# Places of a scatter packed three to a register word, loaded between score products

## The diff under test

The places of three chunks (ten bits each) are put into one 32-bit word: ScalarE copies the places, ScalarE scales the third of each group, and VectorE joins the three with a multiply-add and an OR. TensorE's sequencer no longer loads seven registers once a step. It loads one word at a time, behind every second score product, into six registers in turn, and takes the place of each chunk out of the word with remainder, subtraction, multiplication and division, all by powers of two. The doubling of the place and the offset of the first bank move into the address of the product.

```diff
+PACK, FIELD = 3, 10
+HELD = 6
+NPACK = -(-NCH // PACK)
+PLACE_MAX = 256 * (WBANKS - 1) + NT // 2 * (SUP - 1)
...
                 for st in range(NG):
+                    if st == 1:
+                        dve.wait_ge(S_["places_out"], 2)
+                        link(V.scalar_tensor_tensor(place_low[0:1, 0:NPACK], place_one[0:1, :, 1], float(1 << FIELD),
+                                                    place_one[0:1, :, 0], ALU.mult, ALU.add))
+                        V.tensor_tensor(place_row[0:1, 0:NPACK], place_low[0:1, 0:NPACK], place_top[0:1, 0:NPACK],
+                                        ALU.bitwise_or).then_inc(S_["places_made"], 1)
...
-            A(place_row[0:1, :], bank[5][0:1, 0:NG * KG], ACT.Copy, scale=2.0).then_inc(S_["places_made"], 1)
+            A(place_one[0:1], bank[5][0:1, 0:PACK * NPACK].rearrange("p (k i) -> p k i", i=PACK), ACT.Copy)\
+                .then_inc(S_["places_out"], 1)
+            A(place_top[0:1, 0:NPACK],
+              bank[5][0:1, 0:PACK * NPACK].rearrange("p (k i) -> p i k", i=PACK)[:, PACK - 1, :], ACT.Copy,
+              scale=float(1 << FIELD * (PACK - 1))).then_inc(S_["places_out"], 1)
...
-                place = [[pe.alloc_register(f"place{h}_{i}") for i in range(KG)] for h in range(2)]
-
-                def scores(st):
-
-                    g = NG - 1 - st
+                held = [pe.alloc_register(f"place{i}") for i in range(HELD)]
+
+                def load_places(k):
+                    pe.load(held[k % HELD], place_row[0:1, k:k + 1])
+
+                rest = [None, None]
+
+                def place(c):
+
+                    i = c % PACK
+                    if i == PACK - 1 or rest[0] is None:
+                        rest[:] = pe.snap(held[c // PACK % HELD], min_val=0, max_val=(1 << FIELD * PACK) - 1), 0
+                        if i < PACK - 1:
+                            rest[0] = pe.snap(rest[0] % (1 << FIELD * (i + 1)))
+                    else:
+                        rest[0] = pe.snap(rest[0] - rest[1] * (1 << FIELD * (i + 1)))\
+                            .with_bounds(min_val=0, max_val=(1 << FIELD * (i + 1)) - 1)
+                    rest[1] = (pe.snap(rest[0] // (1 << FIELD * i)) if i else rest[0])\
+                        .with_bounds(min_val=0, max_val=PLACE_MAX)
+                    return rest[1]
+
+                def scores(st, packs=()):
+
+                    g, packs = NG - 1 - st, list(packs)
...
                         ins = T.matmul(score[st % 2][:, k:k + P], feat_rows[:, q % FBUFS, f:f + P], line16[:],
                                        start=True, stop=True)
+                        if packs and c % KG % 2 == 0:
+                            load_places(packs.pop(0))
...
                 pe.wait_ge(S_["places_made"], 1)
-                pe.load(place[0][0:NCH - KG * (NG - 1)], place_row[0:1, KG * (NG - 1):NCH])
                 for st in range(NG):
...
+                    packs = [k for k in range(NPACK - 1, -1, -1)
+                               if KG * g <= min(PACK * k + PACK, NCH) - 1 < KG * g + n]
                     if st + AHEAD < NG:
-                        scores(st + AHEAD)
-                    at = [pe.snap(r, min_val=512 * WBANK, max_val=512 * (WBANK + WBANKS - 1) + NT * (SUP - 1))
-                          for r in place[st % 2][0:n]]
-                    if g:
-                        pe.load(place[(st + 1) % 2], place_row[0:1, KG * (g - 1):KG * g])
+                        scores(st + AHEAD, packs)
+                    else:
+                        for k in packs:
+                            load_places(k)
...
-                        ins = T.matmul(psum[:, bass.ds(at[i], SKEYS)], src_hot[:, KG * st % SRING + i, :],
+                        ins = T.matmul(psum[:, bass.ds(place(c) * 2 + 512 * WBANK, SKEYS)], src_hot[:, KG * st % SRING + i, :],
```

More of the change, by code:

```diff
@@ L113, in ended @@
     return step_of(LAST_CHUNK[u])
+PACK, FIELD = 3, 10
+HELD = 6
+NPACK = -(-NCH // PACK)
+PLACE_MAX = 256 * (WBANKS - 1) + NT // 2 * (SUP - 1)
+assert PLACE_MAX < 1 << FIELD
 FSLOT = 16
@@ L224, in build @@
         key_iota = c.take(KEYS)
-        place_row = c.take(NG * KG, I32)
+        place_one = c.take(PACK * NPACK + 1, I32)[:, 0:PACK * NPACK].rearrange("p (k i) -> p k i", i=PACK)
+        place_low, place_top, place_row = (c.take(NPACK + 1, I32) for _ in range(3))
         key_col = c.take(CROWS, F32)
@@ L674, in _ @@
                                  ALU.bitwise_and))
-            link(V.tensor_scalar(ends_i[:, 3 * CG:4 * CG], ends_i[:, 2 * CG:3 * CG], 256.0 / SUP, 256.0 * WBANK,
-                                 ALU.mult, ALU.add))
+            link(V.tensor_scalar(ends_i[:, 3 * CG:4 * CG], ends_i[:, 2 * CG:3 * CG], 256.0 / SUP, None,
+                                 ALU.mult))
             dve.wait_ge(S_["consts"], NCONST - 1)
@@ L1546, in _ @@
                 pe.wait_ge(S_["slow_keys"], 1)
-                pe.wait_ge(S_["places_made"], 1)
+                pe.wait_ge(S_["places_out"], 2)
                 for i, parts in enumerate(((keys[:, 0], keys[:, 1]), (feat[:, :, 2],))):
```

## What the kernel has to compute

```python
edge_index = jnp.stack([src, dst])            # 40000 edges, dst sorted
x = x + _L0_gnn_ref(_layernorm(x, axis=-1), edge_index, W1, b1, W2, b2)
x = x + _L0_ffn_ref(_layernorm(x, axis=-1)[None], W, Wp, ...)[0]

def _gcn_conv(x, W, b, src, dst, inv_sqrt_deg, n_nodes):
    h = x @ W
    norm = inv_sqrt_deg[src] * inv_sqrt_deg[dst]
    msg = h[src] * norm[:, None]
    return jax.ops.segment_sum(msg, dst, num_segments=n_nodes) + b
```

## Where the time went without the edit

| what | value |
|---|---|
| median of three runs | 809.93 us |
| the profiled execution's own time | 810.3 us |
| span of the profile | 808.5 us |
| TensorE matmuls, busy | 727.6 us (90%), 4182 |
| VectorE, busy | 314.6 us (39%) |
| ScalarE, busy | 307.6 us (38%) |
| GpSimd, busy | 110.8 us (14%) |
| mean granted TensorE clock | 0.914 |

### Its profile

One profiled execution on the slowest core, in us unless ns is written; L12 is line 12 of the kernel. 1 busy time (PEld: TensorE's weight loads), 2 busy tenths in 40 slices (PEclk: granted clock), 3 DMA queues, 4 the chain that ended last, 5 costly groups with the idle time before them and its releaser, 6 DMA issues.

```text
span 808.5 us, 11007 instructions
## 1 busy us (share of the span) xinstructions
PE 727.6 (90%) x4182; PEld 407.3 (50%) x4182; DVE 314.6 (39%) x705; ACT 307.6 (38%) x605; POOL 110.8 (14%) x152
## 2 busy tenths in 40 slices
PE   3566666799979999999999999999899999989997
PEld 2455455455534555555644444445355568434443
DVE  6465333323446201133421011002877667953222
ACT  5445444336645757547542124312034335200000
POOL 4228734000000000000000000000910010300000
PEclk9555555699989999999999999999999999999999
DMA  5300000215344231204201013102421022011111
GB/s 183 137 3 2 3 4 1 81 41 157 100 137 131 79 105 56 94 18 140 97 14 28 15 53 109 61 1 78 177 66 63 1 89 79 1 53 52 53 53 46
DMA packets 20269, 53.75 MB, mean 66 GB/s; under 512 B 4151, under 2 KB 6967, under 8 KB 20208
## 3 DMA queue, kind: packets, MB, share of 16 engines
q1 hardware_dynamic: 18256, 46.40, 18.1%
q0 software_dynamic: 1952, 6.49, 2.1%
HBM read 47.52 MB, written 5.12 MB: 65 GB/s over the span
## 4 chain that ended last, share of the span: by engine, by line
PE 69%; DVE 10%; ACT 9%; DMA 5%; issue 4%; SPq 1%; POOL 0%; ACTq 0%; DVEq 0%
PE psum L1675 19%; PE psum L1652 18%; PE psum L1765 10%; PE psum L1703 8%; PE psum L1528 5%; DMA stage<-in_W 4%; PE psum L1488 3%; ACT arena L1188 3%; PE psum L1449 2%; DVE arena L839 2%; ACT junk L1252 2%; ACT arena L1137 2%; DVE arena L991 1%; ACT arena L1249 1%; DMA arena<-arena 1%
## 5 line engine op out<-in xcount | busy, mean ns | idle before, releaser
L1652 PE MATMUL psum<-arena 128*128 128x417 f16 (+3 forms) x864 | 154.6, 340 | 1.9 <-DVE arena L860 1.9
L1675 PE MATMUL psum<-arena 128*128 128x512 f16 (+1 forms) x720 | 155.9, 379 | 0.0
L1652 PEld LDWEIGHTS psum<-arena 128*128 128x128 f16 (+1 forms) x864 | 85.9, 100 | 69.9 <-DVE arena L860 2.7
L1675 PEld LDWEIGHTS psum<-arena 128*128 128x128 f16 (+1 forms) x720 | 72.2, 100 | 82.7
L1765 PE MATMUL psum<-arena 128*128 128x512 f16 (+1 forms) x480 | 106.8, 383 | 0.6 <-DVE arena L1008 0.6
L1449 PE MATMUL psum<-adj,arena 128*128 128x417 f16 (+3 forms) x480 | 90.9, 350 | 4.9 <-DVE val L854 4.6
L1703 PE MATMUL psum<-arena,adj 128*128 128x512 f16 (+3 forms) x400 | 87.8, 379 | 0.0
L1528 PE MATMUL psum<-arena 128*128 128x130 f16 x313 | 49.8, 291 | 40.4 <-ACT arena L1188 30.3
L1765 PEld LDWEIGHTS psum<-arena 128*128 128x128 f16 (+1 forms) x480 | 48.5, 101 | 57.1 <-issue 2.3
L1449 PEld LDWEIGHTS psum<-adj,arena 128*128 128x128 f16 (+1 forms) x480 | 47.4, 100 | 45.7 <-DVE val L854 5.0
L595 POOL TENSOR_TENSOR arena<-arena,row_bc 128x1024 f32<-128x1024 f32 (+1 forms) x10 | 23.1, 2344 | 301.6 <-DMA arena<-in_x 301.6
(11 more groups left out here) (247 smaller groups left out, 696.3 us busy)
## 6 DMA issues: line engine op xcount, KB each, us to landing
stage<-in_W SPq DMA_DIRECT2D x32, 384.0 KB, 3.1
stage<-in_W SPq DMA_DIRECT2D x22, 512.0 KB, 3.4
arena<-in_x SPq DMA_DIRECT2D x18, 512.0 KB, 7.2
stage<-in_WT SPq DMA_DIRECT2D x12, 512.0 KB, 3.6
out<-arena POOLq DMA_DIRECT2D x9, 512.0 KB, 2.9
stage<-in_WpdT SPq DMA_DIRECT2D x16, 135.5 KB, 2.1
adj<-in_WT SPq DMA_DIRECT2D x4, 512.0 KB, 4.1
arena<-arena SPq DMA_DIRECT2D x60, 4.0 KB, 1.8
```

Source lines behind the costliest of these rows:

```text
L1652: ins = T.matmul(bank[3 * (mt % 2) + j][0:m, 0:n], w1_slot[mt][:, wp, k, 0:m], t1T[tp][:, k, n0:n0 + n], start=(k == 0 and q == 0), stop=( ...
L1675: ins = T.matmul(bank[2 * (t % 3) + j][0:m, :], hT[hp][0:K, k, t * P:t * P + m], w2_slot[k][0:K, wp, j * 512:(j + 1) * 512], start=(k == 0 ...
```

## Measured

Change in run time: +0.67%.

The changed kernel takes 816.14 us (median of five runs, 814.48 to 816.62); in the same series the kernel before took 810.19 us (808.35 to 812.14). The ratio is 1.0067, with a 95% interval of 1.0051 to 1.0083: slower by 5 to 6 us.

A forecast was written before the change was run, and what follows sets the result against it. TensorE's sequencer, loading registers, was taken to bound the loop; of 0.6 to 0.8 us net saved a step, 0.5 us was counted, over 44 steps 22 us, hence 788 us, range 774 to 806.

The forecast's parts named there:

- What bounds the loop: Scatter loop: the real wait is TensorE's sequencer loading seven registers, 1.700 us before the products needing places, not the activation.
- The loads: Scatter loop, TensorE's sequencer: single loads between score products cost 0.71 us a step, 0.99 us less than the seven-register load.
- The arithmetic: Scatter loop: remainder, division, product and subtraction add 0.03 to 0.06 us a chunk, 0.2 to 0.4 us a step.
- The way to the other side: Costly or stalling divisions in the loop: 1.4 us more a step, near 870 us, at half price near 820; slower 0.11.
- Little given back later: Behind the loop: little of the gain is lost, since the weight chain on the activation engine moves with the loop's end.

## Afterwards

### Why the prediction failed

The main cause of the measured outcome: the changed kernel is slower because taking three places out of one word costs TensorE's sequencer as much as the smaller loads save (32.6 against 30.2 us over the loop), and the loop over the edges is bound by that sequencer. With the loads left in place and the unpacking alone taken away (the matrix is then not the edges' own), the kernel took 783.55 us in place of 816.14. Loading the words one at a time between the score products adds about 7 us: with the two or three words of a step loaded in one instruction the kernel took 809.3 us, 0.9981 of the kernel before.

**What bounds the loop: right.** The prediction read the waits that the profile puts down to the activation as the load of seven registers by TensorE's sequencer. The experiments bear that out. A division added to the kernel before, hidden if TensorE or the activation were the limit, cost 16 us (827.19 against 811.19 in the same series).

**The loads: right in sign, too large in size.** The prediction counted 0.99 us a step less, from one load of seven registers at 1.700 us to 7/3 single loads at 0.305 us. A single load did take 0.300 us. But counted by when the sequencer's instructions start, loads and score products together went from 78.2 to 48.0 us in 44 steps, 0.69 us a step. Two things were missing. The 1.700 us is a median: every fourth load of seven registers took only 1.06 us, and the mean of all 44 was 1.54 us. So the recorded durations of the loads in the loop fell from 66.8 to 30.7 us, 0.82 us a step. And what the score products and the pauses around the loads take beside these durations rose from 11.4 to 17.3 us, 0.13 us a step, when 102 loads stood between them in place of 43.

**The arithmetic: the term that was mis-sized, and the step that failed.** The prediction priced an operation at 0.02 us, from an instruction that does seven copies in 0.140 us, and put remainder, division, product and subtraction at 0.03 to 0.06 us a chunk, 0.2 to 0.4 us a step. Copies are no measure for that. In groups of three chunks the instructions took 0.108, 0.184 with 0.032, and 0.149 us, 0.473 us together, where three copies and three addresses had taken 3 x 0.020 + 3 x 0.037 = 0.171 us: 0.10 us a chunk more. Over the loop the arithmetic rose from 25.2 to 57.8 us, 32.6 us or 0.74 us a step, two to four times the forecast; 31.2 us of this are recorded durations (17.6 to 48.8 us). So in place of 0.6 to 0.8 us of sequencer time saved a step, 0.05 us more was spent (0.74 against 0.69).

The Trainium skill, page "Perfetto Trace Analysis", section "Per-instruction lifecycle: what the profiler-reported window actually captures", says that of an instruction of the sequencer alone only the execution is recorded, and fetch, decode and the push of its update are not. The trace agrees in that time passes between the records: in the kernel before, the address took 0.037 us, yet main products followed each other every 0.115 us where nothing but the address stood between them. The other 0.078 us go to the pauses and to handing out the weight load and the product. They are the sequencer's and not the array's: with the division added and an instruction of 0.094 us, the products stood 0.172 us apart, again 0.078 us more, and in the kernel before it is 0.115 us at either level of the clock. The 32 ns instruction that stands apart starts some 0.06 us behind the end of the one before it.

**The way to the other side was named, with too low a chance.** The prediction gave as the strongest way to a slower kernel two costly operations a chunk at 0.17 us, and a time near 820 us if they cost half of that. In kind that is what happened. That the time, 816.14 us, came so near is in part luck, as both terms were smaller than in that sum: it set 1.2 us of arithmetic a step against 0.99 us saved, and 0.74 stood against 0.69. The row that bore it, 0.170 us for register arithmetic behind a single load, had been read and set aside for the cheaper one.

**Little given back later: right.** From the last main product to the end the kernel takes 658.0 us before (808.5 - 150.5), 659.6 after, and 658.0 to 660.0 in the three kernels of the experiments.

### What to carry to other kernels

Where an engine is fed by addresses that depend on data, its sequencer can be the limit while all engines look idle or, as here after the change, nearly full: sum the loads and the register arithmetic of a step with the gaps around them. Packing values to save register loads pays only if unpacking one costs less than loading it: here it saved 0.69 us and cost 0.74 us a step of seven chunks. Price an operation by an instruction of its own kind, and test a forecast that rests on it with that instruction alone. Where instructions of one kind have two durations, take the mean for a sum, not the median. And where the page shows the upper clock ahead of the trace's first entry of the clock, look at how far apart back-to-back products start before you believe it.

### What the runs showed of the hardware

A load of registers by TensorE's sequencer takes longer with their number: 0.300 us for one, about 0.534 us for two, 0.77 us for three, 1.700 us for seven. But every fourth of the loads of seven took 1.06 us, in the kernel before and with the division added (11 of 44 in each). Each load of seven reads the 28 bytes next to those of the load before; whether the place in memory is the reason, no run here shows.

These times do not depend on the clock granted to TensorE. With the unpacking taken away, whose trace has entries of both levels in the loop, 43 single loads at the upper level had a median of 0.302 us and 50 at the lower one 0.301 us, and the register instruction of a product took 0.063 us at both:

```profile
core 0: us, PE busy (x) PEld busy (x) DVE busy (x) ACT busy (x) POOL busy (x), PEclk, DMA share, GB/s
34.50:51.20 16.70, 14.81 (x158) 10.32 (x159) 11.32 (x31) 9.61 (x21) 6.48 (x11) 1.00 0.02 5
99.40:121.80 22.40, 20.56 (x154) 13.55 (x153) 10.44 (x19) 13.53 (x21) 10.17 (x19) 0.50 0.02 3
```

```profile
L1496 PEldq TENSOR_LOAD <-arena x16: 295/302/311, 36.0 to 50.8; - x16
```

```profile
L1496 PEldq TENSOR_LOAD <-arena x25: 295/301/321, 100.0 to 121.8; - x25
```

The Trainium skill, page "Advanced Engine Details and Errata", section "Clock Domains", puts TensorE's sequencer outside the gate of the array's clock; these rows agree.

The mean clock of a whole run says little here. The five runs of the changed kernel have means of 0.992, 0.904, 0.990, 0.908 and 0.993 at 816.62, 816.14, 816.12, 814.48 and 816.37 us. In the trace that was kept, the one with 0.992, the loop has no entry of the clock, which the mean counts as the upper level, but its score products of 128 columns start 0.107 us apart, as at the lower level; where the upper level is on record, in the kernel before, it is 0.055 us. TensorE's busy share of the loop, 0.64 before, 0.90 after, 0.87 with one load a step and 0.67 with the division added, therefore goes with how the same products are spread and not with another clock: by the starts of their products all four loops ran at the lower level but for short stretches. Only with the unpacking taken away, at a busy share of 0.85, did the clock go up and down through the loop. What sets the level there is left open.
